# Row sums of a softmax moved between layouts: two small transfers over memory in place of four products with the identity

## What was changed

The products of `sumT` with the identity are gone, and with them one bank of the ring in each group. SyncE now stores the four rows of `sumT` in a small array in memory, waits until they are there, and loads them back into `rsum` with the queries along partitions: 2048 elements of 4 bytes, each on its own. `attn_mix` waits for this load. `rsum` has two buffers, and its columns are now ordered head first.

```diff
-        rsum = sb("a_rsum", [P, 4 * NS])
+        rsum = sb("a_rsum", [P, 2, 4 * NS])
...
+            def turn_sums(n, copied):
+
+                sp.wait_ge(freed, copied)
+                sp.dma_start(head_sums[n % 2], sumT[0:P:DH, :]).then_inc(sums_out, 16)
+                sp.wait_ge(sums_out, 16 * (n + 1))
+                sp.dma_start(rsum[:, n % 2, :], head_sums[n % 2].rearrange("j (s p) -> p (j s)", p=P), allow_slow_non_contiguous=True).then_inc(sums_in[n % 2], 16)
...
                     if g == 7 and has_next:
                         for st in range(1, NS):
                             turn(b + 1, halves_of[st % 2], st)
+                    if g > 0:
+                        turn_sums(b * NG + g - 1, b * FILLS + AT["sums", g - 1])
                     if not has_next and 2 <= g < 2 + TOE_AHEAD:
                         copy_toeplitz(sp, k_pad, toeplitz, toe_done, g - 2)
+                turn_sums(b * NG + NG - 1, b * FILLS + AT["sums", NG - 1])
...
-                def out_transposes(n, copied, f, step=1):
-
-                    pe.wait_ge(freed, copied)
-                    bank = fill(f)
-                    for st in range(NS):
-
-                        m = nc.tensor.matmul(bank[:, 4 * st:4 * st + 4], sumT[:, st * P:(st + 1) * P], ident[:, 0:P:DH], start=True, stop=True)
-                    m.then_inc(filled, 1)
+                def out_transposes(n, f, step=1):
+
                     pe.wait_ge(oT_done, n + 1)
...
-                def attn_mix(g, n, f, step=1):
-
-                    bank = bank_ready(f)
-                    nc.vector.reciprocal(rsum[:, :], bank[:, 0:4 * NS]).then_inc(freed, 1)
-                    dve.wait_ge(freed, f.now())
+                def attn_mix(g, b_of, f, step=1):
+
+                    n = b_of * NG + g
+                    dve.wait_ge(sums_in[g % 2], 16 * (b_of * (NG // 2) + g // 2 + 1))
+                    part = rsum[:, g % 2, :]
+                    nc.vector.reciprocal(part, part).then_inc(rsum_step, 1)
+                    dve.wait_ge(rsum_step, n + 1)
                     bank = bank_ready(f)
                     wait(dve, x1_done, n)
...
-                def copy_sums():
+                def copy_sums(n):
                     bank = bank_ready()
+                    wait(dve, sums_out, 16 * n)
                     nc.vector.tensor_copy(sumT[:, :], bank[:, :]).then_inc(freed, 1)
```

More of the change, by code:

```diff
@@ L107, in fill_plan @@
             at["am3"] = n
-            n += (t == SUM_AT and g > 0) + 2 * (t == 3 and g > 0)
+            if t == SUM_AT and g > 0:
+                n += 1
+                at["sums", g - 1] = n
+            n += t == 3 and g > 0
             at["out", g - 1] = n
-    at["all"] = at["out", NG - 1] = n + 3
+    at["sums", NG - 1] = n + 1
+    at["all"] = at["out", NG - 1] = n + 2
     return at
@@ L121, with attention_phase @@
 CHUNKS = [4, 0, 1, 2, 3, 5]
-def attention_phase(nc, x, W_T, memory, memory_norm, memory_weight, k, ident, ident_in, k_pad, toeplitz, toe_done, x1, nb):
+def attention_phase(nc, x, W_T, memory, memory_norm, memory_weight, k, ident, ident_in, k_pad, toeplitz, toe_done, head_sums, x1, nb):
     with ExitStack() as ctx:
@@ L186, in attention_phase @@
         mem_in = sem("a_mem_in")
+        sums_out = sem("a_sums_out")
+        sums_in = [sem(f"a_sums_in{i}") for i in range(2)]
+        rsum_step = sem("a_rsum_step")
         k_in = sem("a_k_in")
@@ L213, in attention_phase @@
         SKIP = FILLS - AT["all"]
-        TAIL = 2 + SKIP
+        TAIL = 1 + SKIP
         HIS = 2 + 8
@@ L487, in batch @@
                     if stage == "k0" and has_prev:
-                        out_transposes(b * NG - 1, b * FILLS - TAIL, Count(b * FILLS - TAIL, -TAIL), 1 + SKIP)
+                        out_transposes(b * NG - 1, Count(b * FILLS - TAIL, -TAIL), 1 + SKIP)
                 def scores(g, t, pair):
@@ L546, in batch @@
                             summed(g - 1)
-                            copied = f.now()
                         if t == 3 and g > 0:
-                            out_transposes(b * NG + g - 1, copied, f)
+                            out_transposes(b * NG + g - 1, f)
                 weighted(NG - 1, 3)
@@ L552, in batch @@
                 if not has_next:
-                    out_transposes(b * NG + NG - 1, f.now(), f)
+                    out_transposes(b * NG + NG - 1, f)
             for b in range(nb):
@@ L641, in batch @@
                         if t == 3 and g > 0:
-                            f.n += 2
+                            f.n += 1
                             out_end = f.now()
@@ L734, in attn_mix @@
                         dve.wait_ge(sq_done, 8 * (b + 1))
-                    nc.vector.tensor_tensor(mixed.rearrange("p (h d) -> p h d", d=DH), bank[:, :].rearrange("p (h d) -> p h d", d=DH),
-                                            rsum[:, :].unsqueeze(2).to_broadcast([P, 4 * NS, DH]), ALU.mult).then_inc(freed, step)
-                def copy_sums():
+                    nc.vector.tensor_tensor(mixed.rearrange("p (s j d) -> p s j d", s=NS, d=DH),
+                                            bank[:, :].rearrange("p (s j d) -> p s j d", s=NS, d=DH),
+                                            part.rearrange("p (j s) -> p s j", s=NS).unsqueeze(3).to_broadcast([P, NS, 4, DH]), ALU.mult).then_inc(freed, step)
+                def copy_sums(n):
                     bank = bank_ready()
+                    wait(dve, sums_out, 16 * n)
                     nc.vector.tensor_copy(sumT[:, :], bank[:, :]).then_inc(freed, 1)
@@ L789, in batch @@
                     if stage == "k0" and has_prev:
-                        attn_mix(NG - 1, b * NG - 1, Count(b * FILLS - TAIL, -TAIL), 1 + SKIP)
+                        attn_mix(NG - 1, b - 1, Count(b * FILLS - TAIL, -TAIL), 1 + SKIP)
                 for g in range(NG):
@@ L801, in batch @@
                         if t == SUM_AT and g > 0:
-                            copy_sums()
+                            copy_sums(b * NG + g - 1)
                         if t == 3 and g > 0:
-                            attn_mix(g - 1, b * NG + g - 1, f)
+                            attn_mix(g - 1, b, f)
                         if has_next and (g, t) in XN_AT:
@@ L807, in batch @@
                             xn_lo(b + 1, halves_of[st % 2], st)
-                copy_sums()
+                copy_sums(b * NG + NG - 1)
                 if not has_next:
-                    attn_mix(NG - 1, (b + 1) * NG - 1, f)
+                    attn_mix(NG - 1, b, f)
             loop_first_last(dve, nb, 1, batch)
@@ L1642, in decoder_layer @@
     x2 = nc.dram_tensor("x2_rows", [NHC, P, D], F32).ap()
+    head_sums = nc.dram_tensor("head_sums", [2, 4, S], F32).ap()
     k_pad = nc.dram_tensor("filter_halves", [NHC, 2, K_W], F16).ap()
@@ L1652, in decoder_layer @@
         toe_done = [toe_done0, toe_done1, toe_done2, toe_done3]
-        attention_phase(nc, x, W_T, memory, memory_norm, memory_weight, k, ident, ident_in, k_pad, toeplitz, toe_done, x1, B)
+        attention_phase(nc, x, W_T, memory, memory_norm, memory_weight, k, ident, ident_in, k_pad, toeplitz, toe_done, head_sums, x1, B)
         with (
```

## What the kernel has to compute

```python
scores = jnp.einsum('bsqhd,bthd->bqhst', qh, kh) * scale
probs = jax.nn.softmax(scores, axis=-1)
a_dot = jnp.einsum('bqhst,bthd->bsqhd', probs, vh)
...
out = a_dot * (1.0 - w) + a_mem * w
x = x + out
```

## The kernel as it stood

| | before |
|---|---|
| median of 3 runs | 6685.72 us (6682.32 to 6686.45) |
| profiled execution, own time | 6689.75 us |
| its span | 6687.9 us |
| granted TensorE clock, mean | 0.994 |
| TensorE busy | 6495.5 us, 97% |
| VectorE busy | 5307.9 us, 79% |
| GpSimd busy | 3564.0 us, 53% |
| ScalarE busy | 2847.7 us, 43% |
| `sumT` products on TensorE | 1024 records, 155.8 to 3280.5 us |
| `attn_mix`, `copy_sums` | 128 times each |

### Its profile

One profiled execution on the slowest core, in us unless ns is written; L12 is line 12 of the kernel. 1 busy time (PEld: TensorE's weight loads), 2 busy tenths in 40 slices (PEclk: granted clock), 3 DMA queues, 4 the chain that ended last, 5 costly groups with the idle time before them and its releaser, 6 DMA issues. The chain is left out here.

```text
span 6687.9 us, 99343 instructions
## 1 busy us (share of the span) xinstructions
PE 6495.5 (97%) x34052; PEld 2959.5 (44%) x34052; DVE 5307.9 (79%) x6956; ACT 2847.7 (43%) x3697; POOL 3564.0 (53%) x1883
## 2 busy tenths in 40 slices
PE   7999999999999999999799999999999999999899
PEld 3434444434444434444344444444444444444344
DVE  6667766667766667666699999999999999998787
ACT  3344433444433444334544444444444444444111
POOL 2455444455444555444566676667667666766000
PEclk9999999999999999999899999999999999999999
DMA  4221122221122221122122222222222222222677
GB/s 119 75 66 44 47 70 75 73 67 36 51 74 75 71 66 39 50 75 62 62 78 75 86 79 72 84 81 79 75 86 79 74 82 83 80 72 78 149 185 175
DMA packets 416793, 526.31 MB, mean 79 GB/s; under 512 B 232240, under 2 KB 333104, under 8 KB 416368
## 3 DMA queue, kind: packets, MB, share of 16 engines
q1 hardware_dynamic: 416368, 520.36, 27.3%
HBM read 305.30 MB, written 147.29 MB: 68 GB/s over the span
## 5 line engine op out<-in xcount | busy, mean ns | idle before, releaser
L377 POOL TENSOR_TENSOR a_base<-a_base,a_probs 128x1024 f32<-128x1024 f32 x512 | 1220.6, 2418 | 664.2 <-PE a_ps L511 601.0
L1035 POOL TENSOR_TENSOR c_z<-c_z 128x1024 f32<-128x1024 f32 (+1 forms) x512 | 1096.5, 2142 | 847.7 <-DVE c_z L1310 827.4
L703 DVE TENSOR_REDUCE a_max<-a_ps 128x1 f32<-128x512 f32 x2048 | 1329.3, 685 | 176.9 <-PE a_ps L417 173.6
L1098 PE MATMUL c_y<-c_u_hi,c_toe 128*128 128x512 f16 x3584 | 1359.9, 379 | 7.2 <-DVE c_z L1310 4.7
L1099 PE MATMUL c_y<-c_u_lo,c_toe 128*128 128x512 f16 x3584 | 1359.6, 379 | 0.0
L1100 PE MATMUL c_y<-c_u_hi,c_toe 128*128 128x512 f16 x3584 | 1359.6, 379 | 0.0
L622 ACT ACTIVATE a_probs<-a_score 128x1024 f32<-128x1024 f32 x768 | 772.7, 1024 | 458.4 <-PE a_score L499 427.6
L1310 DVE TENSOR_TENSOR c_z<-c_y,c_cT 128x512 f32<-128x512 f32 x1024 | 678.9, 681 | 180.1 <-PE c_y L1100 175.4
L1189 ACT ACTIVATE c_u_hi<-c_u 128x1024 f16<-128x1024 f32 x512 | 539.9, 1054 | 600.8 <-DVE c_u L1284 591.4
L417 PE MATMUL a_ps<-a_ks,a_qs 96*128 96x512 f16 x2048 | 747.8, 383 | 30.8 <-issue 28.6
L1302 DVE TENSOR_TENSOR c_u_lo<-c_u,c_u_hi 128x1024 f16<-128x1024 f32 x512 | 759.7, 1493 | 3.0 <-ACT c_u_hi L1189 3.0
(11 more groups left out here) (152 smaller groups left out, 9793.5 us busy)
## 6 DMA issues: line engine op xcount, KB each, us to landing
c_toe<-toeplitz_halves SPq DMA_DIRECT2D x64, 704.0 KB, 5.8
a_xin<-in_x SPq DMA_DIRECT2D x64, 512.0 KB, 5.4
a_xres<-in_x SPq DMA_DIRECT2D x16, 2048.0 KB, 9.4
a_qs<-a_qk_hi SPq DMA_DIRECT2D x512, 64.0 KB, 2.0
x_rows<-a_xres SPq DMA_DIRECT2D x16, 2048.0 KB, 6.8
c_xr<-x_rows SPq DMA_DIRECT2D x64, 512.0 KB, 7.1
c_cT<-in_ctx_T SPq DMA_DIRECT2D x64, 512.0 KB, 3.7
c_cr<-in_ctx SPq DMA_DIRECT2D x64, 512.0 KB, 5.2
```

The lines of the kernel that those rows point to most:

```text
L377: nc.gpsimd.tensor_tensor(base[:, g % 2, heads, :], base[:, g % 2, heads, :], block_of(g, t)[:, heads, :], ALU.add).then_inc(added, 1)
L703: nc.vector.reduce_max(maxima[:, g % 2, chunk, c:c + 1], bank[:, :], AX_X).then_inc(freed, 1)
L1035: nc.gpsimd.tensor_tensor(zz[:, :, 0:width], zz[:, :, 0:width], zz[:, :, width:2 * width], ALU.add).then_inc(tree_step, 1)
L1098: nc.tensor.matmul(out[:, :], w_hi, hi[:, cols], start=first, stop=False, skip_group_check=True)
```

## Expected

The prediction took TensorE to bound the attention phase. From 6686 us it took off 104 us for removed products and added 120 us for delays at batch ends, about 6702 us, with a range of 6610 to 6880 us.

## On the chip

New time over old: 1.0072, so slower.

The changed kernel takes 6731.88 us (median of 4 runs, 6727.01 to 6749.52) against 6686.09 us; the ratio is 1.0072, with a 95% interval of 1.0057 to 1.0087. It is 46 us slower. The execution that was profiled is its slowest, 6749.52 us, with a span of 6747.7 us, so what is read from its trace is larger than the medians by up to 18 us. The kernel before was timed again beside the experiments: 6687.59 us beside the first four, 6690.49 beside the fifth.

A forecast was written before the change was run, and what follows sets the result against it.

The forecast's parts named there:

- The removed work: Attention phase: identity products of the sums leave TensorE, saving 0.81 us in each of 128 groups, 104 us.
- The new load: Mid-batch: start, store and load take 8.6 us of about 9.1 available, just in time, so the gain stays.
- 6.4 us for the 2048 single elements: Mid-batch load of the sums: taken as twice a transpose, which lands in 3.2 us.
- 1.7 us for the store: Mid-batch store of the sums: a small store was taken to land in 1.7 us.
- The transposes at a batch's end: Next batch's transposes, held behind group 5's sums: ScalarE, then TensorE, wait about 5 us.
- The hold: Batch's end: SyncE is held some 4.5 us for the store and issuing the load, ahead of the transposes.
- The load of group 6's sums: Batch's end: this load stands behind all the transposes and comes about 3 us late.
- the range's upper end: Every group: single elements landing 2 us too late make VectorE and TensorE wait; kernel near 6880 us.
- 120 us of losses: Batch ends: delayed transposes and group 6's late load cost 8 us in each of 15 batches.

The follow-up runs named there:

- the first four: The change with filter copies first (6706.45 us), row load ahead of last sums (6701.11), 16-element pieces (6691.32); and without the sums' store and load (6609.16).
- the fifth: The change with filter copies, row load and first two transposes (with group 7's maxima) put back ahead of the sums: 6635.20 us.

## Review

### Why the time went the way it was forecast, and where the sizes were off

The change took four small float32 products in each of 128 groups off TensorE and put two transfers over memory in their place. The kernel went from 6686 to 6732 us. **The main cause is the order of the one queue that issues all transfers.** A wait for the sums, a store, a wait for the store and a load now stand ahead of transfers that were in time before. With three groups of these put back ahead (the filter copies in the last batch, the load of rows at a batch's end, the first transposes for the next batch), and everything else of the change kept, the kernel took 6635 us, 97 us less. The Trainium skill, "DMA: Bandwidth & Descriptors", section "Queues, rings and completion order", says that each DMA engine consumes the descriptors of a queue in the order of its ring; the traces agree, as a transfer of 4 KB that landed in 1.7 us before was waited for over 11 us when it stood behind filter copies.

- **The removed work was forecast as 104 us, 0.81 us for each of 128 groups; it is 78 us.** With the products removed and no transfers at all the kernel took 6609 us against 6688. The term was right where TensorE bounds the time: a mid-batch group fell from 15.02 to 14.18 us. It was multiplied by groups where that is not so. Between the sums of groups 5 and 6 the stretch hardly moved (15.20 to 15.11 us), since ScalarE waits for a transpose there, and 0.67 us of a batch's gain went into a longer wait for the residual input in q4, a projection stage of the next batch.

- **The new load was forecast to be just in time in mid-batch; it is, with more room.** The sum was 8.6 us of 9.1, with 6.4 us for the 2048 single elements and 1.7 us for the store. That 1.7 us is the row of the maxima, a transfer from one on-chip tile to another and no store; the store itself was there after 1.8 us. The load lands in 2.9 us, not 6.4, the whole way from the end of the copy takes about 4.7 us, and some 4 us are left before the reciprocals. The forecast of the gain there held; the estimate of the load was over twice too large. The Trainium skill, "DMA: Bandwidth & Descriptors", section "Rules for kernel authors", says that a last dimension that does not lie together becomes one descriptor per element. The traces agree: the queue carried 681,584 packets with single elements and 435,824 with pieces of 16, a difference of 245,760, which is 128 times 2048 - 128.

- **The transposes at a batch's end were forecast 4.5 us late and 5 us dear; they are 2.2 us later and cost 2 us.** The first comes 2.9 us behind the start of the copy of the sums, not 0.7, and the stretch grows from 15.20 to 17.04 us. The mechanism was right: with these transposes issued ahead of the sums it is 15.21 us. The hold was over-sized: the store is there after 1.8 us, and the load issues in 0.36 us.

- **The load of group 6's sums was forecast 3 us late, and the range's upper end had every load late; neither happened.** In the first fifteen batches no reciprocal waits for a load. (The upper end was also worked out too low: 2 us in each of 128 groups are 256 us, which on 6702 gives 6958 us, not 6880.) In place of the late load came a wait that the prediction did not have. The sums of the last group can be issued only when the batch is over, and the load of rows for a later batch stood behind them: it moved from 11.3 us ahead of the new batch to 3.3 us behind its start. Statistics, mix, store and at last the load of the residual input moved with it, and the stretch to q4 grew from 12.23 to 16.07 us. With the rows loaded ahead of the last sums it took 12.82 us, and the kernel 6701 us.

- **The last batch was not in the prediction at all, and the delay there is the largest in one place.** Copies of the filter for the next phase were issued behind the new wait in three groups, with the next score maxima directly behind them, and TensorE waited about 11 us each time: three groups took 83.91 us in place of 45.06. With the filter copies put first they took 53.84 us and the kernel 6706 us. At the very end nothing covers the new load: the last mix waits 4.5 us for it.

- **The sum.** The prediction's 120 us of losses less 104 us of gain gave 6702 us. The measured losses, 6732 - 6609 = 123 us, came out almost as large, but that is luck: of the 120 us forecast only the delay of the transposes was there, at about 30 us in place of 75, and the load of rows and the last batch, which the forecast did not have, made up for the rest. The missing 30 us are nearly all the gain that was taken too large (104 in place of 78). Three places in the queue account for 97 of the 123 us. Of the other 26 us, 12 are sums, and maxima behind them, that stand behind the filter copies (three groups of the last batch took 54.84 us there, 42.54 without transfers), 8 a longer way to q4 (13.45 us against 12.90, 15 times), and 4.5 the wait for the last load (6.09 us from the last copy of sums to the end of the mix, 1.58 without transfers). These are read from the profiled executions, which lie 32 us apart; the rest was not taken apart.

- **Single elements are part of the cause, not beside it.** With the same bytes in pieces of 16 elements and nothing moved the kernel took 6691 us, 41 us less. These 41 us and the 97 us overlap, as both shorten the same waits; what single elements cost in the better order was not tried.

### What to carry to other kernels

A transfer that must wait for a result holds everything that is issued behind it on the same queue. Ahead of adding one, list what follows it in program order in every batch, the first and the last above all, and see how much each has to spare; put what is ready early in front of it. That the new transfer itself is hardly ever waited for is no sign that it is free. And a gain per group is to be counted only in the groups where the relieved engine sets the pace.

### What the runs showed of the hardware

Transfers of 2048 single elements of 4 bytes, 128 times in a run, landed in 2.9 us (median; 2.6 to 4.5) and were issued in 0.36 us, against 1.6 us to land for the same 8 KB in pieces of 64 bytes. The transfers behind them came later: with single elements the 4 KB of maxima landed in 2.5 us (median), with pieces of 64 bytes in 1.7.

After a stall of 4.98 us TensorE ran at the 1.2 GHz level for 4.7 us (granted clock 0.50): products of 512 columns took 0.63 us in place of 0.38, and started 0.43 us apart in place of 0.22. The Trainium skill, "TensorE: Matmul & The Clock Gate", section "Wait — 56ns, not 53.3ns?", gives 426.7 and 215.7 ns from start to start for 512 columns at the two levels, and the trace agrees. The granted clock over the whole span of the profiled executions was 0.994 before, 0.982 with the change, 0.991 with the three places put back and 0.993 without the transfers. In the attention phase alone it was 1.00 before and 0.97 with the change. So the change's stalls cost twice: as idle time, and as slower products behind it.
